# Starting the seven-product pairs at group 8 in place of 12, with the weight sums, the roots and the last quantisation moved

## The chip, the cores and the metric

The kernel runs on one core of a Trainium2 chip. The metric is device time in microseconds (us) of one execution, the lower the better. TensorE is PE in the profile, VectorE is DVE, ScalarE is ACT, GpSimd is POOL, and SP is the engine that only issues transfers.

## The reference, cut to what matters

```python
scale = cond @ norm_w.T + 1.0                              # 128 sequences x 256
h = x * (scale[:, None, :] * rsqrt(mean(x * x) + 1e-6))    # x: 128 x 64 x 256
u = h @ up_w.T                                             # 2048 columns
val, gate = split(u, 2)
h = val * gelu(gate)                                       # 1024 columns
hq = round(h * 127 / max|h|) * max|h| / 127                # one maximum for each token
wq = ternary(down_w) * mean|down_w|
y = hq @ wq.T                                              # 256 columns
return y + x
```

## The kernel before, in words

**Tiling.** The 8192 tokens are 16 tiles of 512, and a tile is four groups of 128 tokens: 64 groups, g = 0 to 63. Every engine has its own program, written out by hand as a queue that runs in order. Semaphores join the queues.

**An ordinary step** (g below `W0` and from `W1` on) projects one group. The up projection has two column halves j and, in each, a gate and a val bank of 512 columns, called units (`unit(g, j)`), which go round `US` = 3 gate banks and 3 val banks. Operands are split in a high and a low fp16 part, so a bank takes six matmuls of 512 columns, and a step takes 24. ACT makes the gelu of a gate bank (`gelu`), DVE multiplies it with the val bank (`combine`), and PE may write a bank again when it has been taken: gate of unit u waits for the gelu of u-3, val of u for the combine of u-3.

**A pair** (groups `W0` to `W1`-1, two by two) is projected by a scheme that needs seven block products where the ordinary one needs eight. It has two phases p, one for each half j, and each phase has seven products of three matmuls, 21 of 512 columns. Phase p stands in the place of group g = W0 + p, so a phase costs what an ordinary step costs less three matmuls. The scheme needs sums and differences of the activations and of the weights:

- `scale_h` (DVE) writes both groups of a pair in `own`; `pair_sums` (POOL) makes `sums`; `own_high`, `sums_high` (ACT) and `own_low`, `sums_low` (POOL) split them; `turn_own`, `turn_sums` (SP) transpose them by DMA.
- `weight_sums(j)` (POOL) makes four sums of half j of the weights in place, in `w_in`. `weight_sum_high(j, s)` (ACT) and `weight_sum_low(j, s)` (DVE) split them into `wt_hi`, `wt_lo`. `joint_weights` (DVE) brings two blocks of the weights to a common scale, `wj_hi`, `wj_lo`; it stands at the end of step 7 on DVE.
- In a phase PE does A11, S1, the fourth product of the phase before (`product_four`, which waits for DVE's `u3_cross`), S2 (which waits for ACT's `copy_one`), A12, the down projection (`downs`), S3 (which waits for DVE's `u2_cross`), and S4. PE starts phase 0 only when `joint_weights` is done.
- DVE's order in a phase is `h_a` of the phase before, `token_scale` (the maximum over 1024 columns), `dequant_scale`, `u2_cross`, `sum_downed` (adding x to the down projection), on even phases two `scale_h`, then `u3_cross`.

**The root of a tile.** ACT squares the four groups of a tile (`square`), POOL takes the power -1/2 (`rms_of`) and multiplies it by a scale, `rms_s`. In the paired part the squares of tile t+2 run in the four phases of tile t, the root in the last of them behind `h_b`, and `scale_h` wants it on DVE in the next phase.

**Quantisation.** `quantised(g)` says how many groups are quantised by the end of step g, `downed(g)` how many are projected down. ACT quantises groups 2 to `W1`-3 (`quantise_here`), DVE the others. The down projection of a group takes eight matmuls of 256 columns. The last group is quantised on DVE through int16 and bf16 (`q_int`, `q_bf`), turned by PE and copied by ACT and DVE.

Of the kernel before, what the change touches and what calls it, by code (L numbers as in the profile page):

```python
# [5 lines left out]
def cond_bitlinear_ffn(nc: bass.Bass, x, cond_norm, up_wT, down_wT, out):  # L6
# [4 lines left out]
    P = 128  # L11
    B, S, D = x.shape
    C = cond_norm.shape[0]
    FF = down_wT.shape[0]
# [16 lines left out]
    W0, W1 = 12, 60  # L31
# [37 lines left out]
    def unit(g, j):  # L69

        return NJ * g + j if g < W0 else NJ * W0 + NJ * (g - W1) + j

# [12 lines left out]
    with ctx:  # L85
# [10 lines left out]
        ident_bf = sb("ident_bf", [P, P], bf16)  # L96
# [66 lines left out]
        q_int = sb("q_int", [P, FF], int16)  # L163
        q_bf = sb("q_bf", [P, FF], bf16)
        qT = sb("qT", [P, QS, NF, P], fp16)
        qT_last = sb("qT_last", [P, NF, P], bf16)
# [9 lines left out]
        last_bank = {G - 3: ps_val[unit(G - 1, 0) % US], G - 2: ps_gate[unit(G - 1, 1) % US]}  # L176
# [74 lines left out]
        qint_ready = sem("qint_ready")  # L251
        q_ready = sem("q_ready")

        identb_ready = sem("identb_ready")
# [161 lines left out]
        def _(pool):  # L416
# [91 lines left out]
            nc.gpsimd.memset(tmax_last[:, :], QMIN).then_inc(identb_ready, 1)  # L508
            pool.wait_ge(const_ready, 5)
            nc.gpsimd.tensor_copy(ident_bf[:, :], ident[:, :]).then_inc(identb_ready, 1)  # L510
# [9 lines left out]
            for g in range(F32G, W0):  # L520
# [32 lines left out]
        def _(act):  # L553
# [24 lines left out]
            def gelu(g, j):  # L578
# [8 lines left out]
                if NJ * W0 <= u < NJ * W0 + US:  # L587

                    if u % US == 2:
                        act.wait_ge(h_b_ready, NPH - 1)  # L590
                    else:
                        act.wait_ge(h_a_ready, NPH - 1 + u % US)
# [3 lines left out]
                nc.scalar.activation(gel[:, u % US, :], ps_gate[u % US][:, :], ACT.Gelu, scale=scale)\  # L596
# [63 lines left out]
            def last_take():  # L660
                act.wait_ge(last_turned[0], 1)
                nc.scalar.copy(qT_last[:, 0:NF // NJ, :].rearrange("p f t -> p (f t)"),
                               ps_gate[2][:, :].bitcast(bf16)[:, 0:CW]).then_inc(last_qT[0], 1)
# [27 lines left out]
            for g in range(F32G, W0):  # L691
# [33 lines left out]
            for p in range(NPH):  # L725
# [18 lines left out]
                one_square(g // NG + 2, g % NG)  # L744
# [12 lines left out]
        def _(dve):  # L757
# [118 lines left out]
            def combine(g, j):  # L876
# [12 lines left out]
                nc.vector.scalar_tensor_tensor(act_h[:, g % HA, j, :], ps_val[u % US][:, :], scale, gel[:, u % US, :],  # L889
# [61 lines left out]
            def quantise_last():  # L951
# [21 lines left out]
            def last_part(lo, hi, i):  # L973
# [4 lines left out]
                nc.vector.scalar_tensor_tensor(act_h[:, (G - 1) % HA, NJ - 1, lo:hi], ps_val[(u + i) % US][:, 0:hi - lo],  # L978
                                               comp[:, NJ - 1, VAL:VAL + 1], gel[:, u % US, lo:hi], ALU.mult, ALU.mult)\
# [5 lines left out]
            def last_group():  # L985
                g, i = G - 1, (G - 1) % 2
                dve.wait_ge(identb_ready, 1)
# [13 lines left out]
                nc.vector.tensor_copy(qT_last[:, NF // NJ:NF, :].rearrange("p f t -> p (f t)"),  # L1001
# [388 lines left out]
```

## Time and profile before

| | |
|---|---|
| median of 3 runs | 383.58 us (383.44 to 383.81) |
| the profiled execution, its own time | 383.08 us |
| its span in the trace | 381.3 us |
| PE busy | 373.3 us, 98% of the span |
| DVE busy | 317.8 us, 83% |
| ACT busy | 266.5 us, 70% |
| POOL busy | 198.2 us, 52% |

Times inside the trace count from the start of the span. A matmul's record is longer than its share of the array, since matmuls are pipelined; the distance between starts is what one costs.

### The profile page before, as it was taken

Reading aid. Unit: us, or ns where it says so; the run is one execution under the profiler, and the core shown is the slowest. Engines: PE = TensorE matmul, PEld = TensorE weight load, DVE = VectorE, ACT = ScalarE, POOL = GpSimd, SP = SyncE. Lnnn points to the kernel's source line nnn. Section 1 sums busy time; section 2 is a strip of 40 time slices with the busy share of each in tenths; the row PEclk is TensorE's granted clock in tenths of the full one; section 3 lists DMA queues with packets and bytes.
Section 4 is the critical chain, followed back from the end, with each engine's and each line's share of the span. In section 5 each row is a group of like instructions: output and inputs, shape, how many; then the busy total and the mean of one; then the engine's idle time right before and its main releaser. Section 6 shows DMA issues by size and latency. Waiting matters only on the chain.

```text
span 381.3 us, 6502 instructions
## 1 busy us (share of the span) xinstructions
PE 373.3 (98%) x1928; PEld 190.9 (50%) x1928; DVE 317.8 (83%) x618; ACT 266.5 (70%) x484; POOL 198.2 (52%) x274
## 2 busy tenths in 40 slices
PE   7999999999999999999999999999999999999996
PEld 4444455555544555454455545454554545454555
DVE  3699799968889887888989788898879889878876
ACT  3556876658878787787778778777877877765221
POOL 2158712454576666657666665766666566633100
PEclk9999999999999999999999999999999999999999
DMA  7255466487964848496584968756494756553533
GB/s 254 100 165 113 110 112 139 116 203 95 199 134 117 162 95 195 96 206 127 129 146 100 193 99 213 120 131 158 88 191 98 160 117 141 104 105 80 111 93 129
DMA packets 127931, 51.91 MB, mean 136 GB/s; under 512 B 119512, under 2 KB 123416, under 8 KB 127896
## 3 DMA queue, kind: packets, MB, share of 16 engines
q1 hardware_dynamic: 127608, 51.24, 62.6%
q8 instruction: 15, 0.25, 0.3%
q10 hardware_dynamic: 288, 0.26, 0.2%
q14 instruction: 20, 0.16, 0.1%
HBM read 13.60 MB, written 8.52 MB: 58 GB/s over the span
## 4 chain that ended last, share of the span: by engine, by line
PE 91%; DVE 5%; DMA 1%; issue 1%; ACT 0%; DVEq 0%; SPq 0%; ACTq 0%
PE ps_y L1304 13%; PE ps_gate L1169 12%; PE ps_gate L1171 11%; PE ps_gate L1170 11%; PE ps_val L1171 6%; PE ps_val L1169 6%; PE ps_val L1170 6%; PE ps_gate L1157 3%; PE ps_gate L1162 3%; PE ps_gate L1160 3%; PE ps_val L1160 3%; PE ps_val L1162 3%; PE ps_val L1157 3%; PE ps_gate L1150 2%; PE ps_val L1150 2%; DVE val_b L904 2%
## 5 line engine op out<-in xcount | busy, mean ns | idle before, releaser
L922 DVE TENSOR_REDUCE tmax<-act_h 128x1 f32<-128x1024 f32 x63 | 76.3, 1212 | 0.9
L482 POOL TENSOR_TENSOR act_h<-val_b,gel 128x512 f32<-128x512 f32 x48 | 61.5, 1282 | 12.3 <-issue 7.1
L651 ACT ACTIVATE q_grid<-act_h,trec 128x1024 f16<-128x1024 f32 x56 | 63.8, 1138 | 2.4 <-DVE trec L931 2.4
L473 POOL TENSOR_TENSOR sums_hl<-sums,sums_hl 128x512 f16<-128x512 f32 x24 | 27.8, 1158 | 67.9 <-ACT sums_hl L609 67.9
L1304 PE MATMUL ps_y<-dw_q,qT 128*128 128x256 bf16 x488 | 62.7, 273 | 0.0
L1304 PEld LDWEIGHTS ps_y<-dw_q,qT 128*128 128x128 f16 x488 | 47.8, 98 | 17.7
L904 DVE TENSOR_TENSOR val_b<-ps_gate,cross 128x512 f32<-128x512 f32 x48 | 33.0, 688 | 20.8 <-PE ps_gate L1171 20.7
L867 DVE SCALAR_TENSOR_TENSOR own<-x_sb,rms_s,scale_tok 128x256 f32<-128x256 f32 x48 | 33.2, 731 | 5.8 <-POOL rms_s L444 5.8
L1169 PE MATMUL ps_gate<-wt_hi,sumsT 128*128 128x512 f16 x96 | 36.5, 380 | 0.3
L1170 PE MATMUL ps_gate<-wt_lo,sumsT 128*128 128x512 f16 x96 | 36.4, 379 | 0.0
L1171 PE MATMUL ps_gate<-wt_hi,sumsT 128*128 128x512 f16 x96 | 36.4, 379 | 0.0
L643 ACT ACTIVATE gel<-ps_gate,comp 128x512 f32<-128x512 f32 x48 | 32.9, 685 | 4.8 <-PE ps_gate L1171 0.5
L896 DVE TENSOR_TENSOR ps_val<-ps_gate,cross 128x512 f32<-128x512 f32 x48 | 33.4, 696 | 2.1 <-PE ps_gate L1171 0.7
L913 DVE TENSOR_TENSOR act_h<-ps_val,gel 128x512 f32<-128x512 f32 x48 | 33.0, 688 | 2.0
L596 ACT ACTIVATE gel<-ps_gate,comp 128x512 f32<-128x512 f32 x28 | 18.9, 677 | 18.7 <-PE ps_gate L1162 18.7
L627 ACT COPY cross<-ps_val 128x512 f32<-128x512 f32 x48 | 28.0, 583 | 2.9
L561 ACT ACTIVATE squares_out<-x_sb 128x256 bf16<-128x256 f32 x64 | 26.3, 411 | 4.9 <-DMA x_sb<-x 4.8
L966 DVE SCALAR_TENSOR_TENSOR y_out<-ps_y,deq,x_sb 128x256 f32<-128x256 f32 x61 | 28.8, 474 | 0.0
L449 POOL TENSOR_TENSOR h_hl<-h,h_hl 128x256 f16<-128x256 f32 x14 | 10.2, 725 | 34.1 <-ACT h_hl L569 34.0
L889 DVE SCALAR_TENSOR_TENSOR act_h<-ps_val,comp,gel 128x512 f32<-128x512 f32 x27 | 20.1, 745 | 9.2 <-PE ps_val L1162 5.4
L633 ACT ACTIVATE gel<-ps_gate,comp 128x512 f32<-128x512 f32 x24 | 16.5, 687 | 15.0 <-PE ps_gate L1171 15.0
L633 ACT ACTIVATE gel<-ps_val,comp 128x512 f32<-128x512 f32 x24 | 16.5, 687 | 13.8 <-PE ps_val L1171 13.8
(175 smaller groups left out, 841.8 us busy)
## 6 DMA issues: line engine op xcount, KB each, us to landing
x_sb<-x SPq DMA_DIRECT2D x15, 512.0 KB, 5.2
out<-y_out SPq DMA_DIRECT2D x15, 512.0 KB, 3.4
w_in<-up_wT SPq DMA_DIRECT2D x4, 512.0 KB, 6.9
scale_tok<-scale_dram SPq DMA_DIRECT2D x15, 128.0 KB
dw<-down_wT SPq DMA_DIRECT2D x1, 1024.0 KB, 5.9
qT<-q_grid SPq DMA_TRANSPOSE x63, 3.2
out<-y_out SPq DMA_DIRECT2D x4, 128.0 KB, 2.0
ownT<-own_hl SPq DMA_TRANSPOSE x24, 2.8
```

What stands on the lines that cost most here:

```text
L482: nc.gpsimd.tensor_tensor(act_h[:, g % HA, j, :], val_b[:, p % 2, :], gel[:, 2 + p % 2, :], ALU.mult)\
L633: nc.scalar.activation(gel[:, p % 2, :], ps_first[p % 2][:, :], ACT.Gelu, scale=comp[:, 1, GATE:GATE + 1])\
L651: nc.scalar.activation(q_grid[:, g % 2, :], act_h[:, g % HA, :, :].rearrange("p j c -> p (j c)"), ACT.Copy, scale=trec[:, g % 2:g % 2 + 1] ...
L867: nc.vector.scalar_tensor_tensor(own[:, i % 2, at:at + KD, :].rearrange("p k c -> p (k c)"), x_sb[:, t % XS, n, :], rms_s[:, t % 2, n:n + ...
L896: nc.vector.tensor_tensor(ps_cross[p % 2][:, :], ps_grow[p % 2][:, :], cross[:, p % 2, :], ALU.add)\
L904: nc.vector.tensor_tensor(val_b[:, p % 2, :], ps_grow[p % 2][:, :], cross[:, p % 2, :], ALU.add)\
L913: nc.vector.tensor_tensor(act_h[:, g % HA, j, :], ps_cross[p % 2][:, :], gel[:, p % 2, :], ALU.mult)\
L922: nc.vector.tensor_reduce(tmax[:, i:i + 1], act_h[:, g % HA, :, :], AX.XY, ALU.max, apply_absolute_value=True).then_inc(tmax_ready, 1)
L1169: nc.tensor.matmul(bank[:, :], left_hi, hi, start=start, stop=False, skip_group_check=not start)
L1170: nc.tensor.matmul(bank[:, :], left_hi, lo, start=False, stop=False, skip_group_check=not start)
L1171: return nc.tensor.matmul(bank[:, :], left_lo, hi, start=False, stop=True, skip_group_check=not start)
L1304: ins = nc.tensor.matmul(y_bank(g)[:, 0:D], qT[:, g % QS, f, :], dw_q[:, f, :], start=(f == 0), stop=(f == NF - 1))
```

## The change

`W0` goes from 12 to 8 and `W1` from 60 to 62, so that 54 groups are paired where 48 were. Since 2·W0 is no longer a multiple of three, the bank of a unit is found by a new function `at(u)`. The weight sums start one step sooner on POOL and their split moves to other steps on ACT and DVE, the last two parts into phase 0. PE waits for the two halves of the split separately. Until group 20 quantisation runs two groups behind in place of one. In the paired part the squares run one phase sooner, and the root is moved ahead of `sums_low` and `h_b`. The last group is quantised straight to fp16 in two halves, on the same fine grid as the others. From `W1` on DVE adds the down projections before it quantises.

```diff
-    W0, W1 = 12, 60
+    W0, W1 = 8, 62
...
-        if g < 8:
+        if g < 20:
             return max(0, g - 2)
-        return min(G, g - 1 if g <= W1 else g)
+        return min(G, g - 1 if g < W1 else g)
...
+    def at(u):
+
+        return u % US if u < NJ * W0 else (u - NJ * W0) % US
...
-                if g in (3, 4):
-                    weight_sums(g - 3)
+                if g in (2, 3):
+                    weight_sums(g - 2)
...
                     if i + 2 < NP:
                         own_low(i + 2)
+                    if g % NG == 3 and g // NG + 2 < NT:
+                        rms_of(g // NG + 2)
+                    if i + 2 < NP:
                         sums_low(i + 2)
                     h_b(p - 1)
-                    if g % NG == 3 and g // NG + 2 < NT:
-                        rms_of(g // NG + 2)
...
+                if g == 3:
+                    weight_sum_high(0, GATE)
                 if g == 4:
-                    weight_sum_high(0, GATE)
                     weight_sum_high(0, VAL)
-                if g in (6, 7):
-                    weight_sum_high(1, (GATE, VAL)[g - 6])
+                    weight_sum_high(1, GATE)
+                if g == 6:
+                    weight_sum_high(1, VAL)
...
-                one_square(g // NG + 2, g % NG)
+                if p == 0:
+                    one_square(g // NG + 2, 0)
+                one_square((g + 1) // NG + 2, (g + 1) % NG)
...
-                nc.vector.tensor_scalar(q_int[:, :], act_h[:, g % HA, :, :].rearrange("p j c -> p (j c)"),
-                                        trec[:, g % 2:g % 2 + 1], 127.0, ALU.mult, ALU.mult).then_inc(qint_ready, 1)
-                dve.wait_ge(qint_ready, 1)
-                nc.vector.tensor_copy(q_bf[:, :], q_int[:, :]).then_inc(q_ready, 1)
+                for j in range(NJ):
+                    nc.vector.tensor_scalar(q_last[:, j * CW:(j + 1) * CW], act_h[:, g % HA, j, :], trec[:, g % 2:g % 2 + 1],
+                                            127.0 * GRID, ALU.mult, ALU.mult).then_inc(q_half, 1)
...
-                if g in (9, 10):
-                    weight_sum_low(1, (GATE, VAL)[g - 9])
...
                     token_scale(n)
                     dequant_scale(n)
+                if p == 0:
+                    weight_sum_low(1, GATE)
                 u2_cross(p)
                 sum_downed(g)
+                if p == 0:
+                    weight_sum_low(1, VAL)
...
+                sum_downed(g)
                 quantise_step(g)
-                sum_downed(g)
                 combine(g, 0)
...
                 if p == 0:
                     pe.wait_ge(wj_ready, 4)
-                    pe.wait_ge(wt_ready, 4)
+                if p < NJ:
+                    pe.wait_ge(wt_ready, 2 * (p + 1))
...
-                pe.wait_ge(q_ready, G)
                 for j in range(NJ):
-                    bank = (ps_gate[2], ps_gate[0])[j][:, :].bitcast(bf16)
+                    pe.wait_ge(q_half, j + 1)
+                    bank = ps_gate[at(u_last + 1 + j)][:, :].bitcast(fp16)
```

## Rows read from the trace of the kernel before

**Rows 1.** The page, the granted clock of TensorE in 40 slices.

```profile
PEclk9999999999999999999999999999999999999999
```

**Rows 2.** The chain that ended last: start us, us, what; down projections.

```profile
56.82 0.87 PE ps_y L1304 x8
...
85.56 0.87 PE ps_y L1304 x8
...
107.18 0.87 PE ps_y L1304 x8
...
345.84 0.87 PE ps_y L1304 x8
```

**Rows 3.** Waits from 84 to 340 us: waiting, releaser, total us, times, longest.

```profile
POOL sums_hl L473 <- ACT sums_hl L609: 67.9, 22, 3.7
...
DVE own L867 <- POOL rms_s L444: 5.8, 10, 0.6
```

**Rows 4.** Timeline at the phase of group 20: start us, us, what, idle before.

```profile
130.46 1.87 DVE L867 SCALAR_TENSOR_TENSOR own<-x_sb,rms_s,scale_tok 128x256 f32<-128x256 f32 x2 [0.57 <-POOL rms_s L444]
...
132.99 0.39 PE L1169 MATMUL ps_gate<-wt_hi,ownT 128*128 128x512 f16 x1 [0.18 <-DVE val_b L904]
```

**Rows 5.** Timeline of DVE at the phase of group 22.

```profile
138.32 1.22 DVE L922 TENSOR_REDUCE tmax<-act_h 128x1 f32<-128x1024 f32 x1
...
140.16 0.70 DVE L896 TENSOR_TENSOR ps_val<-ps_gate,cross 128x512 f32<-128x512 f32 x1
```

**Rows 6.** Timeline of PE in the same phase: the first matmul of S3.

```profile
141.41 0.38 PE L1169 MATMUL ps_gate<-wt_hi,sumsT 128*128 128x512 f16 x1
```

**Rows 7.** Timeline of POOL from 18 us on: split of h, weight sums.

```profile
27.93 0.67 POOL L449 TENSOR_TENSOR h_hl<-h,h_hl 128x256 f16<-128x256 f32 x1 [2.63 <-ACT h_hl L569]
...
30.82 1.28 POOL L493 TENSOR_TENSOR w_in<-w_in 128x512 f32<-128x512 f32 x1
...
42.95 0.67 POOL L449 TENSOR_TENSOR h_hl<-h,h_hl 128x256 f16<-128x256 f32 x1
```

**Rows 8.** Timeline of ACT from 18 us on.

```profile
36.56 2.19 ACT L657 ACTIVATE wt_hi<-w_in,recip 128x1024 f16<-128x1024 f32 x2 [0.73 <-POOL w_in L499]
...
39.45 1.24 ACT L596 ACTIVATE gel<-ps_gate,comp 128x512 f32<-128x512 f32 x2
41.88 0.41 ACT L569 CAST h_hl<-h 128x256 f16<-128x256 f32 x1 [1.19 <-DVE h L873]
...
44.90 0.67 ACT L596 ACTIVATE gel<-ps_gate,comp 128x512 f32<-128x512 f32 x1
...
69.92 0.51 ACT L603 CAST own_hl<-own 128x384 f16<-128x384 f32 x1 [1.36 <-DVE own L867]
...
72.34 0.68 ACT L596 ACTIVATE gel<-ps_gate,comp 128x512 f32<-128x512 f32 x1
```

**Rows 9.** Timeline of DVE from 18 us on.

```profile
45.60 0.75 DVE L889 SCALAR_TENSOR_TENSOR act_h<-ps_val,comp,gel 128x512 f32<-128x512 f32 x1 [1.46 <-ACT gel L596]
...
48.08 0.47 DVE L873 SCALAR_TENSOR_TENSOR h<-x_sb,rms_s,scale_tok 128x256 f32<-128x256 f32 x1
...
56.40 0.22 DVE L789 TENSOR_SCALAR ratio<-power,recip 128x2 f32<-128x2 f32 x1
...
58.09 0.48 DVE L873 SCALAR_TENSOR_TENSOR h<-x_sb,rms_s,scale_tok 128x256 f32<-128x256 f32 x1
...
67.82 1.28 DVE L802 SCALAR_TENSOR_TENSOR wt_lo<-w_in,recip,wt_hi 128x1024 f16<-128x1024 f32 x1
69.01 0.88 DVE L867 SCALAR_TENSOR_TENSOR own<-x_sb,rms_s,scale_tok 128x256 f32<-128x256 f32 x2
```

**Rows 10.** Line L1150, projections in fp32: count, duration in ns min/median/max, starts.

```profile
L1150 PE MATMUL ps_gate<-w_in,hT x16: 592/592/1220, 6.7 to 22.4; 128*128 128x512 f32 x16
```

**Rows 11.** Timeline of POOL near the end.

```profile
350.96 1.83 POOL L482 TENSOR_TENSOR act_h<-val_b,gel 128x512 f32<-128x512 f32 x1 [4.24 <-issue]
```

**Rows 12.** Timeline of DVE at the last quantisation.

```profile
374.60 0.75 DVE L955 TENSOR_SCALAR q_int<-act_h,trec 128x1024 int16<-128x1024 f32 x1
375.38 0.43 DVE L958 CAST q_bf<-q_int 128x1024 bf16<-128x1024 int16 x1
```

More of the change, by code:

```diff
@@ L162, in cond_bitlinear_ffn @@
         q_grid = sb("q_grid", [P, 2, FF], fp16)
-        q_int = sb("q_int", [P, FF], int16)
-        q_bf = sb("q_bf", [P, FF], bf16)
+        q_last = sb("q_last", [P, FF], fp16)
         qT = sb("qT", [P, QS, NF, P], fp16)
-        qT_last = sb("qT_last", [P, NF, P], bf16)
+        qT_last = sb("qT_last", [P, NF, P], fp16)
         y_out = sb("y_out", [P, 2, NG, D], fp32)
@@ L175, in cond_bitlinear_ffn @@
         ps_first = [ps_gate[2], ps_val[2]]
-        last_bank = {G - 3: ps_val[unit(G - 1, 0) % US], G - 2: ps_gate[unit(G - 1, 1) % US]}
+        u_last = unit(G - 1, NJ - 1)
+        last_bank = {G - 3: ps_val[at(unit(G - 1, 0))], G - 2: ps_gate[at(unit(G - 1, 1))]}
         def y_bank(g):
@@ L250, in cond_bitlinear_ffn @@
         deq_ready = sem("deq_ready")
-        qint_ready = sem("qint_ready")
+        q_half = sem("q_half")
         q_ready = sem("q_ready")
-        identb_ready = sem("identb_ready")
+        ident16_ready = sem("ident16_ready")
         last_half = sem("last_half")
@@ L595, in gelu @@
                 act.wait_ge(gate_ready, u + 1)
-                nc.scalar.activation(gel[:, u % US, :], ps_gate[u % US][:, :], ACT.Gelu, scale=scale)\
+                nc.scalar.activation(gel[:, at(u), :], ps_gate[at(u)][:, :], ACT.Gelu, scale=scale)\
                     .then_inc(gelu_ready, 1)
@@ L661, in last_take @@
                 act.wait_ge(last_turned[0], 1)
-                nc.scalar.copy(qT_last[:, 0:NF // NJ, :].rearrange("p f t -> p (f t)"),
-                               ps_gate[2][:, :].bitcast(bf16)[:, 0:CW]).then_inc(last_qT[0], 1)
+                nc.scalar.copy(qT_last[:, 0:NF // NJ, :].rearrange("p f t -> p (f t)").bitcast(int16),
+                               ps_gate[at(u_last + 1)][:, :].bitcast(int16)[:, 0:CW]).then_inc(last_qT[0], 1)
             for n in range(F32G):
@@ L888, in combine @@
                 dve.wait_ge(val_ready, u + 1)
-                nc.vector.scalar_tensor_tensor(act_h[:, g % HA, j, :], ps_val[u % US][:, :], scale, gel[:, u % US, :],
+                nc.vector.scalar_tensor_tensor(act_h[:, g % HA, j, :], ps_val[at(u)][:, :], scale, gel[:, at(u), :],
                                                ALU.mult, ALU.mult).then_inc(h_ready, 1)
@@ L977, in last_part @@
                 dve.wait_ge(last_half, i + 1)
-                nc.vector.scalar_tensor_tensor(act_h[:, (G - 1) % HA, NJ - 1, lo:hi], ps_val[(u + i) % US][:, 0:hi - lo],
-                                               comp[:, NJ - 1, VAL:VAL + 1], gel[:, u % US, lo:hi], ALU.mult, ALU.mult)\
+                nc.vector.scalar_tensor_tensor(act_h[:, (G - 1) % HA, NJ - 1, lo:hi], ps_val[at(u + i)][:, 0:hi - lo],
+                                               comp[:, NJ - 1, VAL:VAL + 1], gel[:, at(u), lo:hi], ALU.mult, ALU.mult)\
                     .then_inc(last_h, 1)
@@ L1000, in last_group @@
                 dve.wait_ge(last_turned[1], 1)
-                nc.vector.tensor_copy(qT_last[:, NF // NJ:NF, :].rearrange("p f t -> p (f t)"),
-                                      ps_gate[0][:, :].bitcast(bf16)[:, 0:CW]).then_inc(last_qT[1], 1)
+                nc.vector.tensor_copy(qT_last[:, NF // NJ:NF, :].rearrange("p f t -> p (f t)").bitcast(int16),
+                                      ps_gate[at(u_last + 2)][:, :].bitcast(int16)[:, 0:CW]).then_inc(last_qT[1], 1)
                 sum_y(g - 3)
@@ L1017, in down_weight_mean @@
                 nc.vector.tensor_scalar(dunit[:, 1:2], dmean[:, :], comp[:, 1, GATE:GATE + 1], None, ALU.mult)
-                chain(nc.vector.tensor_scalar(dunit[:, 2:3], dmean[:, :], 1.0 / 127.0, None, ALU.mult))
+                chain(nc.vector.tensor_scalar(dunit[:, 2:3], dmean[:, :], 1.0 / (127.0 * GRID), None, ALU.mult))
             def ternary_down_weights():
@@ L1252, in half @@
                 if s == GATE:
-                    into(ps_gate[u % US], g, j, s).then_inc(gate_ready, 1)
+                    into(ps_gate[at(u)], g, j, s).then_inc(gate_ready, 1)
                 else:
-                    into(ps_val[u % US], g, j, s).then_inc(val_ready, 1)
+                    into(ps_val[at(u)], g, j, s).then_inc(val_ready, 1)
             def last_val():
@@ L1264, in last_val @@
                     pe.wait_ge(h_ready, before(u + i))
-                    bank = ps_val[(u + i) % US]
+                    bank = ps_val[at(u + i)]
                     parts = [(left[:, p, k, :], w, k) for p, w in ((0, w_hi), (0, w_lo), (1, w_hi)) for k in range(KD)]
@@ L1272, in last_turn @@
             def last_turn():
-                pe.wait_ge(identb_ready, 2)
+                pe.wait_ge(ident16_ready, 2)
                 pe.wait_ge(gelu_ready, unit(G - 1, NJ - 1) + 1)
-                pe.wait_ge(q_ready, G)
                 for j in range(NJ):
-                    bank = (ps_gate[2], ps_gate[0])[j][:, :].bitcast(bf16)
+                    pe.wait_ge(q_half, j + 1)
+                    bank = ps_gate[at(u_last + 1 + j)][:, :].bitcast(fp16)
                     for f in range(NF // NJ):
                         c = j * CW + f * P
-                        ins = nc.tensor.transpose(bank[:, f * P:(f + 1) * P], q_bf[:, c:c + P], ident_bf[:, :])
+                        ins = nc.tensor.transpose(bank[:, f * P:(f + 1) * P], q_last[:, c:c + P], ident_16[:, :])
                     ins.then_inc(last_turned[j], 1)
```

14 lines of the change are left out of this document (7 added, 7 removed).

## The prediction, made before the changed kernel was run

> **What bounds the kernel now.** I read the page first, then the chain that ended last, the waits, and the timelines of each engine in four places: the steps from 25 to 83 us, one phase with a stall, one without, and the last 30 us. The page says that PE is busy nearly throughout, at the full granted clock in every slice [rows 1]. The chain says the same more sharply: it runs through PE almost from start to end, and the distance between two down projections is a clock for everything else. Four phases from group 12 on take 107.18 - 85.56 = 21.62 us, 5.405 a phase [rows 2]. Less 0.87 for the down projection that is 4.53 us for 21 matmuls, 0.216 each. PE is the bound wherever that rhythm holds.
>
> It does not hold everywhere. From the phase of group 12 to that of group 59 the chain needs 345.84 - 85.56 = 260.28 us for 47 phases, and 47 x 5.405 = 254.04. So 6.24 us are lost in the phases. The waits name the place: DVE's `own` waited ten times for POOL's `rms_s`, 5.8 us in all [rows 3] (an eleventh time it is `h`, for groups 60 and 61). One of them in full: `scale_h` starts 0.57 late and its two instructions end at 132.33, so `val_b` is late and PE stops ahead of the fourth product [rows 4]. Once every four phases, then, about 0.55 us.
>
> **What the change takes away.** Six more groups are paired. Each saves three matmuls: 6 x 3 x 0.216 = **3.9 us**. No step elsewhere takes these matmuls back, and the down projections stay as many.
>
> The root: its squares are now done one phase sooner, so POOL can take the root in the time in which it waits for ACT's `sums_high`, 67.9 us over 22 pairs, 3.1 each [rows 3]. `rms_s` is then ready well before DVE wants it. The phases in the middle of a tile have the same two `scale_h` without a late root, and between groups 12 and 16 there is one of those (group 14) in an unbroken 21.62 us [rows 2]. I take the whole **6.2 us**. Bounds: 3.1 if half of it is something else that comes out behind the root, 6.24 as all there is to gain.
>
> **What it adds at the start.** Here most of the working lies, because phase 0 must now start at 56.82 + 0.87 = 57.69 [rows 2], 25 us sooner, and what it needs must be made beside the ordinary steps. I follow one chain, engine to engine. "Sooner" and "later" are against the trace.
>
> 1. POOL starts the weight sums behind the low part of group 4, at 27.93 + 0.63 = 28.56, in place of 30.82; they end, with one other low part between them, at 42.95 - 2.26 = 40.7 [rows 7]. The low parts queued behind are late too, but their transposes still land ahead of steps 5 and 6.
> 2. ACT now wants both halves' sums before the gelu of group 4: `weight_sum_high(1, GATE)` stands in step 4. It starts at 40.75. In the trace two such activations and two squares lie between 36.56 and 39.45, 2.89 us; with one activation fewer (1.05) it is 1.84, so the gelu of (4, 0) starts at 42.6, 3.15 later [rows 8]. PE's gate (5, 1) wants its bank at 43.0 (the chain) and stands 0.3 us.
> 3. DVE combines (0.68 behind the gelu's start, 0.67 long) and scales h of group 7 (0.47), and ACT splits it at 44.5, where it did at 41.88; from there to gelu (5, 0) are 44.90 - 41.88 = 3.02 us, so that is at 47.5 and DVE's combine (5, 0) at 48.2, where it was at 45.60 after a wait for just this gelu [rows 8, 9]. The slip is 2.6 us.
> 4. From now on each step ends in the order DVE `own`, ACT `own_high` to `sums_high`, ACT gelu, DVE combine. From combine (5, 0) to `scale_h` are 2.48 us, so `own` is at 50.7 and ends at 51.58 [rows 9]. In the trace 72.34 - 69.92 = 2.42 us lie between `own_high` and the gelu, 0.67 of it a wait [rows 8]; with `weight_sum_high(1, VAL)` in the wait's place it is 2.8, so gelu (6, 0) is at 54.4 and combine (6, 0) at 55.15. DVE has waited for it 1.3 us, and PE's gate (7, 1) 0.6.
> 5. Combine 0.67, `weight_sum_low` 1.2, and `own` of pair 1 is at 57.0 and ends at 57.9 [rows 9]; 2.42 more to gelu (7, 0), 60.35; combine (7, 0) at 61.1.
> 6. `joint_weights` takes from 56.40 to 58.09 and its last instruction a tenth more [rows 9]: 61.8 to 63.6. PE waits for it before the first matmul of phase 0. With its two small delays PE is done with step 7 at 58.6, so it stands about 5.0 us.
> 7. In phase 0 DVE has combine (7, 1), a token scale (1.7), two `weight_sum_low` (2.4), `u2_cross`, a sum, and two `scale_h` ahead of `u3_cross`. `u2_cross` ends at 67.75, where PE wants it at 67.3; the second weight part is ready at 69.3, PE wants it at 69.1; `own` ends at 70.1, ACT's `own_high` and two squares (one more than usual) at 71.4, `copy_one` at 72.0. S2 of phase 1 therefore starts at 72.0. Without any stall it would start 64.4: 57.69, 18 matmuls and a down projection for phase 0 (4.75), nine matmuls (1.94).
>
> Together **+7.6 us**. The bounds: DVE's own work without the waits for ACT, 1.9 less, and without the slip of 2.6 from POOL, 3.1 in all; above, 2 us more if each handover takes some 0.1 longer and a transpose lands late. None of the seven steps has other cover: behind DVE's `joint_weights` all of PE is queued.
>
> **What it adds later.** At group 20 the quantisation catches up, and one even phase has two token scales. One takes 140.16 - 138.32 = 1.84 us ahead of `u2_cross`; in the even phase of group 22 that ended at 140.86 and PE's S3 started at 141.41, 0.55 us of room [rows 5, 6]. So PE stands **+1.3 us**, once. In the trace this catch-up fell in an ordinary step and cost nothing.
>
> **The end.** Steps 62 and 63 follow straight on the last phase, where four steps did. DVE now quantises groups 60, 61 and 62 in these two, and waits for POOL's product, which ended 4.9 us into the step [rows 11]. Adding up its queue (2.4 us for a token scale with a quantisation, 0.67 a combine, 0.39 a sum) it comes to the last maxima 0.8 us after the gelu that now sets them. Against that the last quantisation: 0.75 and 0.43 through int16 [rows 12] become two instructions that I take as 0.40 apart and 0.48 long (between half of the 0.75 and the 0.47 of an instruction of a quarter its length), and four of the eight transposes are out of the way: 0.6 us. Net **+0.2**, between -0.6 and +0.7.
>
> **The sum**, against the profiled execution's 383.08: -3.9 - 6.2 + 7.6 + 1.3 + 0.2 = -1.0, 382.1. That execution lies 0.5 below the median 383.58, so runs should give **382.5**, 0.3% less than before. Two large gains and one large loss nearly cancel.
>
> **The clock.** The first fp32 projections took up to 1220 ns where the median is 592 [rows 10]: PE behind a pause runs at half rate for some matmuls, though the granted clock in the page shows the full 2.4 GHz level there too. The Trainium skill ("TensorE: Matmul & The Clock Gate", "What's actually happening") says that an idle PE falls to the lower of its two clocks, 1.2 GHz, and gets the full one back after it has been busy. The trace has no pause of this size to show it in mid-run. The pause of 5.0 us in step 6 is a candidate, which makes a rival.
>
> **The rivals.**
> - *The clock falls in the pause.* If the first 9 or so matmuls of phase 0 take 0.43 each, they end 1.9 us later, but DVE and ACT are late there too. Carried through step 7 above, `u2_cross` ends at 68.3, S3 starts at 69.1, `own` ends 0.6 later, and so do `copy_one` and S2 of phase 1; it is 1.9 if DVE gives no cover. 383.1 to 384.4, no change that can be measured. For it: rows 10. Against: the granted clock never drops in the trace.
> - *The chain at the start is shorter.* If POOL's sums do not hold ACT up, the slip of 2.6 us in steps 2 and 3 is gone and PE waits only for DVE and the handovers: 379.9. With those hidden too, 378. For it: DVE still waits in my schedule. Against: ACT's queue is in order and the sums cannot start before 28.5.
> - *The other side: the root takes the stalls only in part.* POOL's root, 1.5 us, now stands ahead of `sums_low` and `h_b`. If it ends after ACT has done `sums_high`, `h_b` and the transposes of the sums are late and the stall comes back a phase later. Price: 0.5 us a tile, up to 6.2 in all, 388.7; it makes the kernel slower as soon as 1.9 us stay. Against: POOL waits 3.1 us a pair at just this place [rows 3], twice the root.
> - *The chain at the start is longer*, from late transposes of the first pair, which SP issues behind `turn_quantised` of group 3: 2 us more, 384.5, and slower with the clock's fall on top, 385.
>
> **The numbers.** Forecast 0.42, its own range 381.3 to 383.6; clock 0.22; shorter chain 0.18; stalls that stay 0.08; longer chain 0.10. A change under 0.2%, 0.77 us, cannot be told from none, so faster is below 382.8 and slower above 384.35. Of the forecast 0.30 lies on the faster side and 0.12 in between; with the shorter chain faster has 0.48; the clock adds 0.18 to the middle, 0.30; slower has 0.04 from the clock and 0.18 from the last two, 0.22. From 379.5 to 385.0 lie about eight in ten.
>
> **What would show it.** The profile after should have: a pause of PE of 4 to 6 us at about 58, ended by DVE's `wj_lo`; the last weight sum of POOL at 40.7; a wait of ACT at about 39 to 40.7 for `w_in`; no wait of `own` or `h` for `rms_s` in the phases; down projections 5.405 apart but for groups 8, 9 and 20; at group 20 a wait of 1.3 us of PE for `ps_val`. The prediction is wrong if PE starts phase 0 before 60 (then about 379) or if stalls remain every fourth phase (then above 384).

## The result and the profile after

The changed kernel takes **388.25 us**, median of 4 runs (387.98 to 388.7), against 383.69 for the kernel before in the same comparison (4 runs, 383.44 to 384.18): a ratio of 1.0118, 95% interval 1.0101 to 1.0136. It is 1.2% slower. The prediction was 382.5 with a range that ended at 385.0, so it was wrong in sign, and the time lies outside its range. The profiled execution took 388.7 us, its span is 386.9, where before it was 381.3: 5.6 us more.

First the granted clock of TensorE on the page after. It was 9 in every slice before [rows 1]; now two slices show 7:

```profile
PEclk9999997999999998999999999999999999999999
```

The chain that ended last, of the kernel after (start us, us, what), is to be read by the distance of its down projections:

```profile
63.12 0.27 DVE wj_lo L806
63.49 0.58 PE ps_gate L1179
...
74.31 0.87 PE ps_y L1315 x8
...
79.71 1.75 PE ps_y L1315 x16
...
86.06 0.49 DVE y_out L974
...
92.17 0.87 PE ps_y L1315 x8
...
130.01 0.91 PE ps_y L1315 x8
...
136.14 0.76 ACT q_grid L656
136.90 4.64 DMA qT<-q_grid
...
142.62 0.49 ACT own_hl L608
143.11 0.41 ACT squares_out L566 x2
143.52 0.49 ACT ps_val L625
144.06 0.61 PE ps_gate L1179
...
152.57 0.87 PE ps_y L1315 x8
...
363.40 0.87 PE ps_y L1315 x8
```

From group 12 (92.17) to group 19 (130.01) are 37.84 us, seven phases of 5.405; from group 22 (152.57) to group 61 (363.40) are 210.83, 39 phases of 5.405. Nothing at all is lost there, where before every fourth phase lost half a microsecond [rows 2, 3]. All that was lost is in three places: ahead of group 9, between 79.71 and 92.17, and between groups 19 and 22, where three phases (16.2 us) took 22.56.

The waits of the kernel after (waiting, releaser, total us, times, longest). Of `own` for `rms_s` there is no line any more; the ones to look at are of one time each:

```profile
PE ps_gate L1179 <- DVE wj_lo L806: 4.9, 1, 4.9
ACT q_grid L656 <- DMA qT<-q_grid: 4.3, 1, 4.3
PE ps_gate L1179 <- ACT ps_val L625: 3.1, 1, 3.1
PE ps_gate L1179 <- DVE ps_val L905: 1.0, 1, 1.0
PE ps_y L1315 <- DVE y_out L974: 0.6, 1, 0.6
```

**Where the 5.6 us come from**, in the terms of the prediction:

| term | predicted | read from the trace after |
|---|---|---|
| matmuls of six groups | -3.9 | -3.9 |
| stalls of the root | -6.2 | -6.2 |
| the start, up to the down projection of group 9 | +7.6 | +8.3 |
| 79.71 to 92.17 | 0 | +0.8 |
| catch-up at group 20 | +1.3 | +6.3 |
| the end | +0.2 | +0.1 |
| trace begins later | 0 | +0.3 |
| sum | -1.0 | +5.7 |

The start: without a stall the down projection of group 9 would stand six matmuls behind the 64.4 of the prediction, at 65.7, plus 0.3 because in this trace the first fp16 projection already starts that much later; it stands at 74.31. The next line: 12.46 us less two phases and a second down projection of 0.87. The end: 386.9 - 363.40 = 23.5, where 381.3 - 345.84, less two ordinary steps of 24 x 0.216 + 0.87, gives 23.4.

**The start came as it was forecast, engine by engine.** ACT and then DVE in the timeline of the kernel after (start us, us, what, idle before):

```profile
40.62 1.15 ACT L662 ACTIVATE wt_hi<-w_in,recip 128x1024 f16<-128x1024 f32 x1 [1.02 <-POOL w_in L503]
42.47 1.24 ACT L601 ACTIVATE gel<-ps_gate,comp 128x512 f32<-128x512 f32 x2
...
47.36 0.67 ACT L601 ACTIVATE gel<-ps_gate,comp 128x512 f32<-128x512 f32 x1
```

```profile
48.06 0.75 DVE L898 SCALAR_TENSOR_TENSOR act_h<-ps_val,comp,gel 128x512 f32<-128x512 f32 x1 [1.46 <-ACT gel L601]
...
54.98 0.75 DVE L898 SCALAR_TENSOR_TENSOR act_h<-ps_val,comp,gel 128x512 f32<-128x512 f32 x1 [1.29 <-issue]
...
60.94 0.75 DVE L898 SCALAR_TENSOR_TENSOR act_h<-ps_val,comp,gel 128x512 f32<-128x512 f32 x1 [0.48 <-issue]
...
63.04 0.35 DVE L806 TENSOR_SCALAR wj_lo<-w_lo,ratio 128x512 f16<-128x512 f16 x1
...
67.59 0.70 DVE L905 TENSOR_TENSOR ps_val<-ps_gate,cross 128x512 f32<-128x512 f32 x1 [0.66 <-PE ps_gate L1181]
```

The forecasts for the same moments were 40.75, 42.6, 47.5 for ACT and 48.2, 55.15, 61.1 and 63.6 (end of the joint weights) for DVE. All came 0.1 to 0.2 sooner in trace time, 0.4 to 0.5 counted from the first fp16 projection. Behind them it is the other way round: from the end of the joint weights to S2 of phase 1 are 72.85 - 63.39 = 9.5 us, where the forecast had 72.0 - 63.6 = 8.4.

The windows of the kernel after (us, busy us of each engine with its count, PEclk, DMA share, GB/s) behind PE's two long pauses:

```profile
64.00:69.00 5.00, 5.00 (x15) 1.82 (x14) 4.20 (x9) 1.29 (x3) 0.00 (x0) 0.51 0.76 137
...
140.00:150.00 10.00, 6.88 (x29) 3.06 (x28) 3.76 (x8) 6.18 (x12) 2.16 (x3) 0.83 0.39 78
```

From 64 to 69 us the granted clock is 0.51, which is the lower of the two levels, 1.2 GHz; PE had waited 4.9 us before it. The matmuls of the phase stand 0.43 apart instead of 0.216. Behind the pause at group 20 it is the same for six matmuls and a down projection.

**Group 20 in detail.** `quantise_here` of group 18 writes into the buffer of `q_grid` that group 16 used, so ACT must wait until SP's transpose of group 16 has landed. ACT, then the last matmul of PE's fourth product, then SP's queue, in the kernel after:

```profile
130.70 1.14 ACT L656 ACTIVATE q_grid<-act_h,trec 128x1024 f16<-128x1024 f32 x1
...
136.14 1.14 ACT L656 ACTIVATE q_grid<-act_h,trec 128x1024 f16<-128x1024 f32 x1
141.56 1.15 ACT L656 ACTIVATE q_grid<-act_h,trec 128x1024 f16<-128x1024 f32 x1 [4.28 <-DMA qT<-q_grid]
142.62 0.49 ACT L608 CAST own_hl<-own 128x384 f16<-128x384 f32 x1
```

```profile
133.78 0.38 PE L1181 MATMUL ps_gate<-wt_hi,ownT 128*128 128x512 f16 x1
```

```profile
134.24 1.21 SPq L326 DMA_TRANSPOSE ownT<-own_hl  x1
135.54 1.26 SPq L335 DMA_TRANSPOSE sumsT<-sums_hl  x1
136.90 2.19 SPq L343 DMA_TRANSPOSE qT<-q_grid  x1
```

Group 16 is quantised by 131.84, but SP's queue holds the pair's two transposes ahead of it. The first of them, `turn_own`, writes a buffer of `ownT` that PE's fourth product still reads. The last matmul of that product starts at 133.78, and SP's wait for it ends in the issue at 134.24. POOL's low part of `own` had ended at 128.94, so it was not what SP waited for. The two issues take until 136.80. So the transpose of group 16 is issued at 136.90, 5.1 us after its data were ready, and lands at 141.5. ACT's third quantisation waits 4.28 us, and behind it in ACT's queue stand `own_high`, a square and `copy_one`, on which PE's S2 waits:

```profile
137.52 0.39 PE L1179 MATMUL ps_gate<-wt_hi,sumsT 128*128 128x512 f16 x1 [0.99 <-DVE ps_val L905]
...
144.06 0.61 PE L1179 MATMUL ps_gate<-wt_hi,sumsT 128*128 128x512 f16 x1 [3.12 <-ACT ps_val L625]
144.46 0.63 PE L1180 MATMUL ps_gate<-wt_lo,sumsT 128*128 128x512 f16 x1
144.88 0.63 PE L1181 MATMUL ps_gate<-wt_hi,sumsT 128*128 128x512 f16 x1
```

The 6.3 us in parts: up to 137.52, the first matmul of S3, PE is 1.35 late (0.2 ahead of the down projection and 1.15 behind it), the DVE stall that the prediction had priced at 1.3. Then 14 more matmuls end at 140.78, and 144.06 - 140.78 = 3.3 come from the transpose. Then six matmuls in 2.53 instead of 1.30 and a down projection in 1.29 instead of 0.87: 1.65 from the lower clock.

### The profile page after: what moved, and what is told of

It reads as the page before. It is cut to its first block, busy times and chain, and to the rows that moved or that the text cites. A ratio compares the mean times of both kernels' runs of the same rounds, so it can differ in the third digit from the quotient of the medians.

```text
span 386.9 us, 6536 instructions
## 1 busy us (share of the span) xinstructions
PE 370.9 (96%) x1910; PEld 192.0 (50%) x1910; DVE 314.4 (81%) x622; ACT 277.7 (72%) x498; POOL 212.5 (55%) x292
## 4 chain that ended last, share of the span: by engine, by line
PE 88%; DVE 4%; ACT 3%; issue 2%; DMA 2%; DVEq 0%; ACTq 0%
PE ps_gate L1179 14%; PE ps_gate L1181 14%; PE ps_gate L1180 14%; PE ps_y L1315 13%; PE ps_val L1181 7%; PE ps_val L1180 7%; PE ps_val L1179 7%; PE ps_gate L1160 2%; PE ps_val L1160 2%; DMA qT<-q_grid 1%; PE ps_gate L1167 1%; PE ps_gate L1172 1%; PE ps_gate L1170 1%; PE ps_val L1167 1%; PE ps_val L1172 1%
## 5 line engine op out<-in xcount | busy, mean ns | idle before, releaser
L486 POOL TENSOR_TENSOR act_h<-val_b,gel 128x512 f32<-128x512 f32 x54 | 68.5, 1269 | 16.2 <-issue 11.4
L913 DVE TENSOR_TENSOR val_b<-ps_gate,cross 128x512 f32<-128x512 f32 x54 | 37.3, 691 | 30.5 <-PE ps_gate L1181 30.5
L1179 PE MATMUL ps_gate<-wt_hi,sumsT 128*128 128x512 f16 x108 | 41.4, 384 | 4.1 <-ACT ps_val L625 3.1
L905 DVE TENSOR_TENSOR ps_val<-ps_gate,cross 128x512 f32<-128x512 f32 x54 | 37.8, 699 | 8.4 <-PE ps_gate L1181 5.3
L648 ACT ACTIVATE gel<-ps_gate,comp 128x512 f32<-128x512 f32 x54 | 37.1, 687 | 6.3
L1180 PE MATMUL ps_gate<-wt_lo,sumsT 128*128 128x512 f16 x108 | 41.4, 384 | 0.0
L1181 PE MATMUL ps_gate<-wt_hi,sumsT 128*128 128x512 f16 x108 | 41.4, 384 | 0.0
L922 DVE TENSOR_TENSOR act_h<-ps_val,gel 128x512 f32<-128x512 f32 x54 | 37.3, 691 | 3.1 <-issue 0.4
L638 ACT ACTIVATE gel<-ps_gate,comp 128x512 f32<-128x512 f32 x27 | 18.5, 687 | 17.9 <-PE ps_gate L1181 17.9
L463 POOL TENSOR_TENSOR sums<-own 128x128 f32<-128x128 f32 x27 | 12.3, 457 | 31.1 <-DVE own L876 31.1
L472 POOL TENSOR_TENSOR own_hl<-own,own_hl 128x384 f16<-128x384 f32 x27 | 24.6, 913 | 2.7 <-ACT own_hl L608 2.7
L1179 PE MATMUL ps_gate<-wj_hi,ownT 128*128 128x512 f16 x54 | 20.9, 387 | 4.9 <-DVE wj_lo L806 4.9
```

The source lines that it names most:

```text
L486: nc.gpsimd.tensor_tensor(act_h[:, g % HA, j, :], val_b[:, p % 2, :], gel[:, 2 + p % 2, :], ALU.mult)\
L638: nc.scalar.activation(gel[:, p % 2, :], ps_first[p % 2][:, :], ACT.Gelu, scale=comp[:, 1, GATE:GATE + 1])\
L648: nc.scalar.activation(gel[:, 2 + p % 2, :], ps_grow[p % 2][:, :], ACT.Gelu, scale=comp[:, 1, GATE:GATE + 1])\
L905: nc.vector.tensor_tensor(ps_cross[p % 2][:, :], ps_grow[p % 2][:, :], cross[:, p % 2, :], ALU.add)\
L913: nc.vector.tensor_tensor(val_b[:, p % 2, :], ps_grow[p % 2][:, :], cross[:, p % 2, :], ALU.add)\
L922: nc.vector.tensor_tensor(act_h[:, g % HA, j, :], ps_cross[p % 2][:, :], gel[:, p % 2, :], ALU.mult)\
```

## The experiments

Each was compared with the kernel before on the same chip. The edits are against the changed kernel where nothing else is said. Times are medians in us.

**1. SP turns group 16 ahead of the pair's transposes**, in the phase of group 20 alone.

```diff
                 g = W0 + 2 * i
+                if g == 20:
+                    turn_quantised(g - 1)
                 if i + 1 < NP:
...
-                if i >= 1:
+                if i >= 1 and g != 20:
                     turn_quantised(g - 1)
```

> The changed kernel with one difference: in the phase of group 20, SP issues the transpose of group 16 ahead of the two transposes of the next pair, in place of behind them. Queue theory: in the changed kernel the quantisation of group 18 on ACT waits 4.28 us for the landing of group 16's transpose, because SP has it behind waits for the pair's low parts; the phases 19 to 22 lose 6.3 us. With the order turned round that transpose is issued at about 132 and lands before 136, the wait goes, and 1.0 to 1.5 us of loss stay for the second token scale on DVE: 388.25 - 5.0 = 383.3 us. Rival (the two token scales on DVE and the two quantisations on ACT are the cost by themselves): the order of the transposes changes nothing by more than 1 us, 387.3 to 388.3.

Measured 383.53 against 383.46, ratio 1.0001 (0.9977 to 1.0025): 4.5 us of the 4.6 between the changed kernel and the one before are gone. SP's queue and ACT of this kernel:

```profile
131.10 4.93 SPq L343 DMA_TRANSPOSE qT<-q_grid  x2
136.40 1.21 SPq L326 DMA_TRANSPOSE ownT<-own_hl  x1
```

```profile
138.30 2.17 ACT L658 ACTIVATE q_grid<-act_h,trec 128x1024 f16<-128x1024 f32 x2
```

The two quantisations of the catch-up now follow each other with no wait, and the granted clock from 140 to 150 us is 1.00. `turn_own` starts 4.2 us behind the down projection of group 19 here (136.40 less 132.17) as in the changed kernel (134.24 less 130.01): it waits for PE either way and loses nothing by standing second. The expectation named POOL's low parts as what SP waited for, and in that it was wrong. Between the down projections of groups 19 and 21, 132.17 and 144.40, are 12.23 us, 1.42 more than two phases: the forecast DVE stall, alone. One line moved in one queue takes away 4.9 of the 6.3 us, and with it its cause is shown.

**2. Catch up at group 8 instead of 20.**

```diff
-        if g < 20:
+        if g < 8:
             return max(0, g - 2)
```

> The changed kernel with the catch-up of the quantisation at group 8 (as the kernel before has it) in place of 20; group 8 is now phase 0. Queue theory: group 6 is quantised in phase 0 and needs the landing of group 4's transpose, which SP issued at 62 us, so no wait for a transfer; the 6.3 us at group 20 are gone and phase 0 gets a token scale (1.7 us, of which 0.66 fall in a wait of DVE) and a quantisation on ACT (1.05): 388.25 - 6.3 + 1.1 = 383.0 us. Rival (a catch-up costs about the same wherever a phase has to take it): 388.

Measured 382.74 against 383.46, ratio 0.999 (0.9965 to 1.0015). In the chain of this kernel nothing is lost from group 12 on. The rival, 388, is refuted. Phase 0 now has two token scales, and the start, counted from the first fp16 projection to the down projection of group 9, is some 0.6 longer.

**3. The root and the squares alone**, put into the kernel before (the two parts of the diff ahead of the prediction that move `rms_of` and `one_square`, and nothing else).

> The kernel before with only the squares one phase sooner and the root ahead of the low part of the sums. Theory: the whole 6.24 us that the phases of the kernel before lose every fourth group go, 383.7 - 6.2 = 377.5 us. Rival (the longer distance is made up by other parts of the change, as the later quantisation, and the root alone lets the stall come out elsewhere): 380.5 us or more.

Measured 376.89 against 383.46, ratio 0.983 (0.979 to 0.9871); its span is 374.9 against 381.3, 6.4 less. The stalls are gone whole.

**4. Pairs from 12 to 62.** The changed kernel with `W0` back at 12 and with it the weight sums, their split and the catch-up of the kernel before.

```diff
-    W0, W1 = 8, 62
+    W0, W1 = 12, 62
...
-        if g < 20:
+        if g < 8:
             return max(0, g - 2)
...
-                if g in (2, 3):
-                    weight_sums(g - 2)
+                if g in (3, 4):
+                    weight_sums(g - 3)
...
```

> The changed kernel with pairs from 12 again (to 62 as changed), the weight sums and their split in the steps of the kernel before, and the catch-up of the quantisation in step 8, an ordinary one; the root, the order at the end and the last quantisation stay as changed. Theory (the start and group 20 are all that the change loses): 383.7 - 6.2 for the root - 1.3 for two more paired groups + 0.1 for the end = 376.3 us. Rival (the end of the changed kernel, with two ordinary steps in place of four, costs more than 1 us): 377.5 us or more.

Measured 377.05 against 383.46, ratio 0.9817 (0.9767 to 0.9866). Within the noise the start and group 20 are thus all that the change loses. Expected had been 376.3. The four executions lie from 375.07 to 378.42, too far apart to show the gain of the one pair more: the median is no lower than that of experiment 3. Experiment 12 takes this up.

**5. PE kept busy in the pause, a miss.** Experiment 2 with 21 matmuls whose result nobody reads, ahead of the wait for the joint weights, so that the clock would not fall.

```diff
+                    pe.wait_ge(gelu_ready, last_early(1))
+                    for _ in range(21):
+                        nc.tensor.matmul(ps_gate[1][:, :], w_hi[:, 0, GATE, 0, 0:P], w_hi[:, 0, GATE, 0, :],
+                                         start=True, stop=True)
                     pe.wait_ge(wj_ready, 4)
```

> The kernel of run e2 with 21 matmuls of 512 columns more, whose result nobody reads, in PE's queue ahead of phase 0. They fill 4.5 of the 4.9 us in which PE stood. Theory (the pause itself costs by the clock): the granted clock, 0.51 from 64 to 69 us in the changed kernel, stays at 1.00; the twelve matmuls of phase 0 that took 0.43 each take 0.216, DVE's u2_cross no longer waits 0.66 us and phase 1 comes 0.7 to 0.95 us sooner: 382.7 - 0.8 = 381.9 us. Rival (phase 0 is bound by DVE and ACT, the clock costs nothing): the clock stays up and the time is that of e2, 382.7.

Measured 388.08 against 383.48, ratio 1.0117 (1.0083 to 1.015). The matmuls stood behind another wait, the one for the transposes of pair 0, and ran only when it was over:

```profile
64.02 7.43 PE L1212 MATMUL ps_gate<-w_hi 128*128 128x512 f16 x21 [5.21 <-DMA ownT<-own_hl]
```

So it says nothing of the clock on the path. What it did show: `ownT` landed at 63.9 in this run, 0.3 behind the joint weights. In the changed kernel it landed at 62.6 and the joint weights were done at 63.39. Phase 0 has two releasers within a microsecond, and taking one away frees little.

**6. The joint weights in step 3 of DVE**, from experiment 2, to take them out of the chain.

```diff
                 sum_downed(g)
+                if g == 3:
+                    joint_weights()
                 combine(g, 0)
...
-                if g == 7:
-                    joint_weights()
```

> The kernel of run e2 with the joint weights made in step 3, where DVE waited 2.91 us for a gelu, in place of the end of step 7. Theory (the chain of handovers between DVE and ACT sets phase 0, the joint weights are only its last link): PE no longer waits for the joint weights but for ACT's gelu (7, 1), which ends at 62.5, so it starts 1.0 us sooner, and the rest follows by 0.8 to 0.9: 382.7 - 0.85 = 381.9 us. Rival (DVE's work alone sets the start): the whole 1.7 us of the joint weights are gained, 381.0.

Measured 384.13 against 383.48, ratio 1.0023 (1.0002 to 1.0045), 1.4 more than experiment 2. Beside POOL's weight sums the same instructions of DVE took several times as long. DVE and POOL of this kernel:

```profile
37.15 1.55 DVE L804 TENSOR_SCALAR wj_lo<-w_lo,ratio 128x1024 f16<-128x1024 f16 x1
38.63 1.35 DVE L806 TENSOR_SCALAR wj_lo<-w_lo,ratio 128x512 f16<-128x512 f16 x1
```

```profile
38.50 1.33 POOL L501 TENSOR_TENSOR w_in<-w_in 128x512 f32<-128x512 f32 x1
```

The second of them is the `wj_lo` of DVE shown of the kernel after, 0.35 us there and 1.35 here. Behind them PE stood 0.82 us for a combine (at 40.70) and 0.65 for a gelu (at 45.41).

**7. The last quantisation in fp16 halves, alone**, in the kernel before.

```diff
-                nc.vector.tensor_scalar(q_int[:, :], act_h[:, g % HA, :, :].rearrange("p j c -> p (j c)"),
-                                        trec[:, g % 2:g % 2 + 1], 127.0, ALU.mult, ALU.mult).then_inc(qint_ready, 1)
-                dve.wait_ge(qint_ready, 1)
-                nc.vector.tensor_copy(q_bf[:, :], q_int[:, :]).then_inc(q_ready, 1)
+                for j in range(NJ):
+                    nc.vector.tensor_scalar(q_last[:, j * CW:(j + 1) * CW], act_h[:, g % HA, j, :], trec[:, g % 2:g % 2 + 1],
+                                            127.0 * GRID, ALU.mult, ALU.mult).then_inc(q_half, 1)
```

> The kernel before with only the last quantisation in two fp16 halves. Theory: two instructions of 0.48 us, 0.40 apart, in place of 0.75 and 0.43, and four transposes out of the way: 383.5 - 0.6 = 382.9 us. Rival (the halves cost 0.6 each and the copies through int16 take as long as what was saved): no change, 383.5.

Measured 382.76 against 383.48, ratio 0.9985 (0.9968 to 1.0001). The 0.7 us less are near the 0.6 that the prediction took, and cannot quite be told from none.

**8. The start eased**: experiment 6, `weight_sum_high(1, GATE)` behind the gelu of (5, 1) on ACT, and nine unread matmuls, at the same place as in experiment 5.

```diff
                 gelu(g - 1, 1)
+                if g == 6:
+                    weight_sum_high(1, GATE)
...
                     weight_sum_high(0, VAL)
-                    weight_sum_high(1, GATE)
```

> The kernel of run e2 with three edits at the start: the joint weights in step 3, the first split of the second half's weight sums on ACT behind the gelu (5, 1) in step 6 in place of ahead of the gelu (4, 0) in step 4, and nine matmuls that nobody reads ahead of phase 0. Theory (the chain begins where ACT waits for POOL's weight sums in step 4): gelu (4, 0) comes 2 us sooner, DVE's combine 1.4 sooner, and this slip runs through to phase 0; with the joint weights (0.85) and the clock (0.8) that is 382.7 - 3.1 = 379.6 us. Rival (the chain is set by the work of DVE and ACT in steps 6 and 7): the split's new place gains nothing, 381.0.

Measured 386.08 against 383.48, ratio 1.0066 (1.0042 to 1.009). It shares the fault of experiment 5: PE waited 5.56 us for `ownT` and then ran the nine matmuls, 0.43 apart, on the path. It decides nothing on ACT's queue.

**9. Root and last halves in the kernel before.**

> The kernel before with the root and its squares one phase sooner and the last quantisation in two fp16 halves; pairs stay from 12 to 60. Theory: the two gains add up, 376.9 - 0.7 = 376.2 us.

Measured 376.88 against 383.86, ratio 0.9802 (0.9769 to 0.9834), where 376.2 had been expected: 7.0 us below its kernel before, and experiment 3 was 6.6 below its own. So 0.4 of the 0.7 for the last halves show, within the noise. One execution of 2230.83 us is left out.

**10. PE kept busy ahead of the wait for the pair's transposes.** Experiment 2 with 22 unread matmuls in the right place.

```diff
                 grow, over, one = ps_grow[p % 2], ps_cross[p % 2], ps_first[p % 2]
+                if p == 0:
+                    pe.wait_ge(gelu_ready, last_early(1))
+                    for _ in range(22):
+                        nc.tensor.matmul(ps_gate[1][:, :], w_hi[:, 0, GATE, 0, 0:P], w_hi[:, 0, GATE, 0, :],
+                                         start=True, stop=True)
```

> The kernel of run e2 with 22 matmuls of 512 columns whose result nobody reads, as in e5, but ahead of PE's wait for the transposed own blocks. In e5 they stood behind that wait, began at 64.0 us when the transpose landed, and lay on the path at half rate. Clock theory: now they fill 4.75 us of the pause, the granted clock stays at 1.00 in phase 0, its matmuls take 0.216, and phase 1 comes 0.7 to 0.95 us sooner: 382.7 - 0.8 = 381.9 us. Rival (phase 0 is bound by DVE, ACT and the transposes): 382.7.

Measured 383.33 against 383.86, ratio 0.9988 (0.9958 to 1.0018), the same as experiment 2. PE of this kernel, and its window:

```profile
57.93 4.91 PE L1210 MATMUL ps_gate<-w_hi 128*128 128x512 f16 x22
63.01 0.38 PE L1179 MATMUL ps_gate<-wj_hi,ownT 128*128 128x512 f16 x1 [0.16 <-DMA ownT<-own_hl]
...
68.81 0.39 PE L1179 MATMUL ps_gate<-wt_hi,sumsT 128*128 128x512 f16 x1 [1.94 <-DVE ps_val L905]
```

```profile
64.00:69.00 5.00, 3.06 (x18) 1.56 (x17) 4.72 (x11) 3.77 (x5) 0.00 (x0) 1.00 0.67 129
```

The clock stays full and phase 0 runs at 0.216 a matmul. What PE wins it gives back 1.94 us later to DVE: the down projection of group 9 is at 74.47, in experiment 2 at 74.33, and that is 50.06 us behind the first fp16 projection in both. In this setting the fallen clock at the start was hidden behind DVE.

**11. The start eased, again.** Experiment 2 with the joint weights in step 5 (POOL's weight sums are over), the split as in experiment 8, SP's `turn_own(0)` a step sooner, and 12 unread matmuls in the place of experiment 10.

```diff
+                elif g + AHEAD == W0:
+                    turn_own(0)
                 elif g + 1 == W0:
-                    turn_own(0)
                     turn_sums(0)
...
+                if g == 5:
+                    joint_weights()
...
```

> The kernel of run e2 with all that e1 to e8 point to at the start. SP transposes the own blocks of the first pair in step 6, ahead of the turn of group 3 (in e5 and e8 PE waited 5.2 and 5.6 us for just this transpose); the joint weights are made in step 5, where DVE waits 1.46 us and POOL is idle (in e6 they stood beside POOL's weight sums, and their six instructions took 6.0 us in place of 1.7); the split of the second half's sums stands behind the gelu (5, 1) in step 6; 12 unread matmuls keep PE busy ahead of the wait. Theory (the start is a chain over DVE, ACT and SP, and each of these was a link): gelu (7, 1) ends about 1.3 us sooner, PE starts phase 0 at about 61.5 in place of 63.5 and at full clock: 382.7 - 2.8 = 379.9 us. Rival (with these links gone another of the same length stands behind them, in steps 6 and 7): 381.5 or more.

Measured 381.13 against 383.86, ratio 0.9925 (0.9898 to 0.9951), 1.6 less than experiment 2 (2.0 less if each is counted from its own kernel before) where 2.8 had been expected. PE of this kernel:

```profile
60.74 0.38 PE L1181 MATMUL ps_gate<-wj_hi,ownT 128*128 128x512 f16 x1 [0.87 <-ACT gel L602]
...
66.68 0.39 PE L1181 MATMUL ps_gate<-wt_hi,sumsT 128*128 128x512 f16 x1 [2.12 <-DVE ps_val L907]
```

Phase 0 starts 2.1 us sooner than in experiment 2, and then stands 2.1 us for `u2_cross`, behind two token scales and a part of the weights on DVE. Behind this wait the clock fell after all: from 67.4 to 71.0 the granted clock is 0.53, the lower level. ACT's `copy_one` ends at 70.82 and S2 of phase 1 starts at 71.62, with PE never idle in between, so by an estimate from these rows up to 0.8 us of the missing gain went there. All that the start needs of DVE must be done by then: the joint weights were only the wait that came last.

**12. Pairs from 12 to 62, a second time**, the kernel of experiment 4 beside experiments 9 to 11.

> The kernel of run e4 once more, on the same chip as the kernel of e9, from which it differs by two more paired groups at the end (60 and 61), the order of sums and quantisation there, and quantisation that catches up in step 62. Theory: six matmuls of 0.216 us less, and 0.1 to 0.8 us of a later last maximum on DVE: 376.2 - 1.3 + 0.5 = 375.4 us. Rival (the end takes all of it back): 376.2 or more.

Measured **375.8** against 383.86, ratio 0.9775 (0.9744 to 0.9807): the fastest of all, 2.2% below the kernel before. Against experiment 9 it is 1.1 less, for one more pair; six matmuls are 1.3. In experiment 4, on another chip, the same kernel took 377.05, so a difference of 1 us between runs on two chips says little.

## Why the prediction was wrong, step by step

**The failed step is "What it adds later".** It costed the catch-up at group 20 as a second token scale on DVE, +1.3 us, and stopped there. The second *quantisation* on ACT that comes with it was never followed. It wants a free buffer of `q_grid`, so the landing of the transpose of group 16, which stands in SP's queue behind two transposes, and the first of these waits until PE has read the buffer that it writes. That cost 3.3 us of wait and 1.65 of lowered clock, 4.9 in all; experiment 1 took them away by a change of order in SP's queue, and left 1.42, the forecast stall. The text had SP's queue among its rivals, but only for the first pair.

**The start was right in mechanism and 1.5 us short.** Up to the joint weights the steps hold to 0.2 us in trace time. The 0.7 that the start cost more (8.3 for 7.6) comes behind them, and the lowered clock, at which the forecast did not run, can be all of it: PE is never idle from 63.49 to the down projection at 74.31, `u2_cross` waits 0.66 for it, and `copy_one` ends 0.36 ahead of S2, so that S2 could have come up to 1.0 sooner at full rate. That is a bound and not a measurement; experiment 10 found the cost to be nothing where DVE has a second token scale in phase 0. The other 0.8 the prediction did not have: in phases 2 and 3 DVE still works off its lag and PE waits 0.6 for `y_out` before a down projection.

**The removed parts were right.** The stalls of the root were taken whole: -6.2 in the trace after, 6.4 in span and 6.6 in median by themselves (experiment 3). The matmuls came at 0.216 each. The end was +0.1 for +0.2, and the last halves by themselves 0.7 for 0.6 (experiment 7, with an interval that just touches none; 0.4 on top of the root in experiment 9).

**The rivals.** *The clock falls in the pause* came true, in two places: 0.51 of full from 64 to 69 us, behind 4.9 us of waiting, and six matmuls and a down projection at the lower level at group 20, where no rival had put it. The Trainium skill ("TensorE: Matmul & The Clock Gate", "What's actually happening") has an idle PE fall to 1.2 GHz, and in that this trace agrees. Rows 10, from which the prediction argued the rival, show something else: from 6.6 to 10.4 us of the kernel before, where those four slow matmuls are, the granted clock is 1.00, and what slowed them is open. The price of the fall was at most 1.0 at the start, where 0.6 was forecast with DVE's cover, and 1.65 at group 20, where PE waits for nobody behind the pause. *The shorter chain* is refuted by ACT's wait of 1.02 for `w_in` and DVE's of 1.46. *The stalls that stay* are refuted by experiment 3. *The longer chain from SP's first transposes* was nearly there: in the changed kernel `ownT` landed at 62.6, 0.8 ahead of the joint weights, and in the profiled runs of experiments 1, 5 and 10 PE had it 0.1 to 0.4 behind them.

**What the change is worth, part by part.** Starting at 8 in place of 12 saves 2.6 us of matmuls and costs 9.1 at the start and 6.3 at group 20. With the catch-up moved and the start eased (experiment 11) it is still 5 us slower than the same kernel that starts at 12 (experiment 12). Whether a start at 8 with still less on DVE in phase 0 would break even was not tried.

## What to carry to other kernels

When work is moved to another step, follow each instruction that comes with it, on its own engine, and for each buffer that it writes find who frees it and what stands ahead of that in its queue; here the DVE half of a catch-up was priced, at 1.3 us, and the ACT half cost 4.9. A pause of PE in mid-run is not over when it ends: its price is read from the next wait in line, all of the lowered clock where PE is the bound (1.65 us at group 20), none where another engine is late anyway (experiment 10). And parts of a change that gain (here 6.6 us for a root taken sooner) are worth running by themselves before they are buried under one that loses.

## What the runs showed of the hardware

- The granted clock fell to the lower level behind pauses of PE of 4.9 and 3.1 us, and in experiment 11 behind one of 2.1 (one of 0.9 had gone before); behind 1.94 us in experiment 10 and 1.0 at group 20 it stayed full. While it is low, matmuls of 512 columns stand 0.43 us apart instead of 0.216.
- An fp16 `tensor_scalar` of DVE from SBUF to SBUF is 3 to 4 times as long beside POOL's `tensor_tensor` in fp32: 1.55 us for 0.48 (1024 columns), 1.35 for 0.35 (512), in experiment 6. The Trainium skill ("Advanced Engine Details and Errata", "VectorE Performance Modes") says that DVE's second port is shared with GpSimd and the two hold each other up. These rows agree, and in experiment 11, where POOL had nothing beside them but operations on 4 columns, the same two instructions took 0.48 and 0.34. No run took POOL away with DVE's step left the same.
- A transpose of `q_grid` took 4.64 us from issue to landing at group 20, behind two other transposes in the queue, where the page after gives a median of 3.2 for it.
